# Attention scores of a four-layer graph stack: two projections per group, and row maxima that pass through VectorE and a DMA transpose instead of TensorE

## The chip, the cores and the metric

The kernel runs on 8 NeuronCores of one Trainium2 chip (two dies of four cores). The 128 graphs are split evenly: each core takes 16, and no core talks to another. The metric is the device time of the slowest core in microseconds (us).

## What is computed

Each graph has 128 nodes with 128 features. Four layers follow each other, each with a residual and a layer norm. The change touches the first one, a masked attention with 8 heads of 16 features:

```python
q = split_heads(node_state @ Wq.T)
k = split_heads(node_state @ Wk.T)
v = split_heads(node_state @ Wv.T)
scores = jnp.einsum('bhqd,bhkd->bhqk', q, k) / math.sqrt(HEAD_DIM)
log_adj = jnp.log(adjacency + 1e-06)
scores = scores + log_adj[:, None, :, :]
attn = jax.nn.softmax(scores, axis=-1)
out = jnp.einsum('bhqk,bhkd->bhqd', attn, v)
out = out.transpose(0, 2, 1, 3).reshape(b, n, HIDDEN)
return out @ Wo.T + bo
```

Behind it come a gated graph network (five rounds of `m = h W_l; agg = A^T m; h = GRU(agg, h)` with A = (adj != 0)), a graph convolution with normalised degrees, and a sum over neighbours with a two-layer network. The kernel takes the softmax as exp(score - row maximum) times (adj + 1e-6), divided by its row sum.

## The kernel before

**Groups.** A core works on 4 groups t = 0 to 3 of 4 graphs, so one tile is 128 partitions by 512 columns (`G`, `W`). Two groups share a lane of the attention's buffers (`PAIR`), and all four interleave.

**Order.** Every engine runs a written list, `SCHEDULE`, one string per engine with words such as `maxes:1.4` (step, group, piece). A second table, `BANKS`, says which piece uses which of the 8 PSUM banks, and after which other piece. `take` (L1144) waits on TensorE until the reader of the bank's former content is done. Semaphores carry all other dependences. Engines and queues work strictly in the order of their list, so an instruction that waits holds up everything behind it.

**Attention before.** The 8 heads form 2 sets (`r`) of 4. The host lays the weights of queries and keys out in blocks of 32 rows, 16 of zeros and 16 of a head (`in_blocks`, L1431). `project` (L1215) makes queries and keys for each set: 4 products of 128x512 fp32 per group. ScalarE copies the queries to `qT` (`queries`, L711). ScalarE, or VectorE for group 0, copies the keys to `kT` and adds a row of ones in each block (`keys`, L718 and L954; `one_rows`). `query_rows` (L1240) makes the scores of 4 heads with query rows on the partitions, 16 products with 32 rows of contraction each. `maxes` (L961) takes the maximum of each row, one VectorE instruction per head, into `maxima`, a tile of zeros with one column in 32 in use. `turn_maxima` (L1247, recorded at L1176) turns that on TensorE, 4 products. `lower_queries` (L970) subtracts the result from `qT` on VectorE, over 128x512. The row of ones in the keys then carries the maximum into the second scores. `key_rows` (L1252) makes these, with key rows on the partitions, and `exps` (L733) reads them. `weigh` (VectorE, L976) and `weigh_in_place` (GpSimd, L660) multiply by the adjacency, `attend` (L1259) multiplies by the values, and `turn_heads`, `normalise` (L998), `turn_attended` and `project_out` finish the layer.

**GRU.** A round of a group is: `state_high` (ScalarE) and `state_low` (GpSimd, L668) split the state in two fp16 parts, `turn_state` (L545, SyncE's queue) turns both by one DMA transpose of 128x1024 fp16, `neighbours` (L1334) sums over neighbours, six gate pieces (`gate_parts`, L1300) follow, and ScalarE and VectorE work through `sums_high`, `sums_low`, `hidden_half`, `reset_gate`, `gated`, `before_tanh`, `candidate`, `update_gate`, `old_state`, `renew` and `new_state` (L1094).

**Warm-up.** `warm_up` (L1196) issues products that nobody reads; `WARM_UPS` holds how many each place gets. The first place has 8 and stands ahead of everything else on TensorE.

**Queue of SyncE.** All DMAs are issued by SyncE in its list's order; a wait there holds up the loads behind it.

## Time and profile before

| what | value |
|---|---|
| median of 3 runs | 205.76 us (205.70 to 205.99) |
| the profiled execution, slowest core | 206.18 us |
| its span on core 4, first to last instruction | 204.3 us |
| spans of the 8 cores | 202.2 to 204.3 us |
| granted TensorE clock of the cores, mean | 0.994 to 1.000 |
| busy: TensorE / VectorE / ScalarE / GpSimd | 190.2 / 163.2 / 154.2 / 99.5 us |

The time of an execution is a little longer than the span, here by 1.9 us. "Busy" is time in which an engine works on instructions; a TensorE instruction's end is modelled. In the profile a fp32 product of TensorE appears as two records, as it passes the array twice. A releaser of a wait is inferred from semaphores.

### The profile page before, as it was taken

To read this page: it belongs to the slowest core of one execution; us is meant where nothing else is said; L and a number is where in the kernel's file an instruction comes from. 1 tells how busy PE (TensorE), PEld (TensorE's weight loads), DVE (VectorE), ACT (ScalarE), POOL (GpSimd) and SP (SyncE) were. 2 spreads that over 40 slices of the span, in tenths; PEclk is the share of its full clock that TensorE was granted. 3 is DMA by queue.
4 is the path that set the end of the run, shared out by engine and by line. 5 is a ranking of instruction groups with operands and counts; after the bars stand their busy time and mean duration, and the time that the engine had idled before them with its cause. 6 is when DMAs were issued, how large, how long until landed. Compare 5 with 4: busy or idle time off the path is not lost.

```text
span 204.3 us, 4945 instructions; the slowest of 8 cores (202.2 to 204.3 us)
## 1 busy us (share of the span) xinstructions
PE 190.2 (93%) x1716; PEld 117.7 (58%) x1716; DVE 163.2 (80%) x376; ACT 154.2 (75%) x330; POOL 99.5 (49%) x126
## 2 busy tenths in 40 slices
PE   7999999999999999999999999999998799798861
PEld 2565567777777655565554454544554476676640
DVE  0279999989899898898979998999999965765231
ACT  2127487798968999789898979898869599955631
POOL 6000747572972679744324265136223742787631
PEclk9999999999999999999999999999999999999997
DMA  3739900100140233311562251425110600003110
GB/s 115 216 114 238 300 15 3 51 5 3 25 134 5 51 29 76 55 33 20 103 55 55 50 106 24 79 51 105 23 29 0 56 0 2 0 0 94 41 50 26
DMA packets 27975, 12.44 MB, mean 61 GB/s; under 512 B 21552, under 2 KB 26032, under 8 KB 27952
## 3 DMA queue, kind: packets, MB, share of 16 engines
q1 hardware_dynamic: 27952, 12.14, 27.2%
q8 instruction: 14, 0.23, 0.6%
q14 instruction: 9, 0.07, 0.1%
HBM read 5.85 MB, written 1.05 MB: 34 GB/s over the span
## 4 chain that ended last, share of the span: by engine, by line
PE 71%; DVE 7%; ACT 7%; issue 6%; DMA 4%; POOL 3%; POOLq 0%; DVEq 0%; ACTq 0%; SPq 0%
PE bank L1300 27%; PE bank L1236 9%; PE bank L1220 7%; PE bank L1176 6%; PE bank L1181 5%; DMA hn<-h 4%; PE bank L1269 4%; PE bank L1342 4%; PE bank L1388 3%; PE bank L1200 3%; ACT squares L772 2%; POOL h L671 2%; ACT w_in L691 2%; PE bank L1194 2%; PE bank L1380 2%
## 5 line engine op out<-in xcount | busy, mean ns | idle before, releaser
L1300 PE MATMUL bank<-agg,w_in 128*128 128x512 f16 x180 | 45.2, 379 | 0.0
L671 POOL TENSOR_TENSOR h<-hT,h 128x512 f16<-128x512 f32 x20 | 23.1, 1159 | 44.6 <-ACT h L796 44.4
L1300 PE MATMUL bank<-h,w_hh 128*128 128x512 f16 x180 | 44.8, 379 | 0.0
L666 POOL TENSOR_TENSOR e<-e,adj_eps 128x512 f32<-128x512 f32 x16 | 20.5, 1297 | 26.5 <-ACT adj_eps L709 16.4
L1300 PEld LDWEIGHTS bank<-h,w_hh 128*128 128x128 f16 x180 | 16.8, 98 | 17.8 <-DVE hT L1097 0.5
L1300 PEld LDWEIGHTS bank<-agg,w_in 128*128 128x128 f16 x180 | 16.5, 98 | 17.8 <-issue 2.7
L967 DVE TENSOR_REDUCE maxima<-bank 128x4 f32<-128x512 f32 x32 | 20.6, 680 | 1.9 <-PE bank L1236 1.9
L1077 DVE SCALAR_TENSOR_TENSOR bank<-bank,unscale,hn 128x512 f32<-128x512 f32 x20 | 15.1, 756 | 3.0 <-PE bank L1300 2.6
L1220 PE MATMUL bank<-xT,w_qk 128*128 128x512 f32 x32 | 16.8, 644 | 0.1
L827 ACT ACTIVATE hn<-bank,w_gru 128x512 f32<-128x512 f32 x20 | 13.6, 685 | 3.9 <-DVE bank L1077 3.7
L808 ACT ACTIVATE bank<-bank,b_half,half_unscale 128x512 f32<-128x512 f32 x20 | 14.9, 747 | 1.9 <-PE bank L1300 1.9
L614 POOL TENSOR_TENSOR rstd<-mean_square,power 128x4 f32<-128x4 f32 (+1 forms) x10 | 9.0, 897 | 14.4 <-ACT squares L772 14.4
L814 ACT ACTIVATE t_r<-bank,b_half,half_unscale 128x512 f32<-128x512 f32 x20 | 15.5, 776 | 0.4 <-PE bank L1300 0.2
L1091 DVE SCALAR_TENSOR_TENSOR bank<-bank,hn 128x512 f32<-128x512 f32 x20 | 13.9, 696 | 1.8 <-ACT hn L827 1.6
L821 ACT ACTIVATE bank<-bank,b_half,half_unscale 128x512 f32<-128x512 f32 x20 | 14.9, 744 | 0.5 <-PE bank L1300 0.4
L1062 DVE SCALAR_TENSOR_TENSOR agg<-bank,agg 128x512 f16<-128x512 f32 x20 | 13.7, 683 | 1.8 <-ACT agg L801 1.8
L1069 DVE SCALAR_TENSOR_TENSOR hn<-t_r,bank 128x512 f32<-128x512 f32 x20 | 13.6, 678 | 1.0 <-ACT t_r L814 0.8
L801 ACT ACTIVATE agg<-bank 128x512 f16<-128x512 f32 x20 | 11.9, 593 | 3.1 <-PE bank L1342 3.0
L1097 DVE SCALAR_TENSOR_TENSOR hT<-bank,kept 128x512 f32<-128x512 f32 x20 | 13.7, 687 | 0.4
L796 ACT ACTIVATE h<-hT 128x512 f16<-128x512 f32 x20 | 12.6, 629 | 1.8 <-DVE hT L1097 1.7
L1083 DVE SCALAR_TENSOR_TENSOR kept<-bank,hT 128x512 f32<-128x512 f32 x20 | 13.6, 681 | 0.4 <-ACT bank L821 0.4
L1342 PEld LDWEIGHTS bank<-adj_on,hn 128*128 128x128 f16 x160 | 10.4, 98 | 6.0 <-issue 1.8
(130 smaller groups left out, 402.6 us busy)
## 6 DMA issues: line engine op xcount, KB each, us to landing
xT<-in_x_T SPq DMA_DIRECT2D x4, 256.0 KB, 3.1
x<-in_x SPq DMA_DIRECT2D x4, 256.0 KB, 7.4
adjT<-in_adj_T SPq DMA_DIRECT2D x4, 256.0 KB, 8.5
adj<-in_adj SPq DMA_DIRECT2D x4, 256.0 KB, 6.3
out<-x SPq DMA_DIRECT2D x3, 256.0 KB, 2.6
w_tail<-in_tail SPq DMA_DIRECT2D x1, 457.5 KB, 6.1
w_gru<-in_gru SPq DMA_DIRECT2D x1, 387.0 KB, 7.0
w_l<-in_L_weight_T SPq DMA_DIRECT2D x1, 320.0 KB, 5.2
```

What stands on the lines that cost most here:

```text
L666: pool.tensor_tensor(ev, ev, adj_eps[t % PAIR][:], ALU.mult).then_inc(prob_sb[1].sem, 1)
L671: pool.tensor_tensor(h16[t % LANES][:, 1, cols], hT[t][:, cols], h16[t % LANES][:, 0, cols], ALU.subtract).then_inc(hlo_sb[t], 1)
L808: act.activation(half, half, ACT.Identity, scale=half_unscale[:, l:l + 1], bias=b_half[:, 2:3]).then_inc(half_sb[t].sem, 1)
L814: act.activation(t_r[t % LANES][:, cols], place("r", t, s)[:, 0:CW], ACT.Tanh, scale=half_unscale[:, l:l + 1], bias=b_half[:, 0:1]).then_i ...
L821: act.activation(gate, gate, ACT.Tanh, scale=half_unscale[:, l:l + 1], bias=b_half[:, 1:2]).then_inc(z_sb[t].sem, 1)
L967: dve.tensor_reduce(maxima[t % PAIR][:, r, :, j, 0], by_graph(place("s", t, h)[:]), AX_X, ALU.max).then_inc(max_sb.sem, 1)
L1077: dve.scalar_tensor_tensor(inner, inner, unscale[:, l:l + 1], cand[t % LANES][:, cols], ALU.mult, ALU.add).then_inc(pre_sb[t].sem, 1)
L1091: dve.scalar_tensor_tensor(gate, gate, 1.0, cand[t % LANES][:, cols], ALU.subtract, ALU.mult).then_inc(new_sb[t].sem, 1)
L1220: pe.matmul(dst[:], w_qk[r][:, which * P:(which + 1) * P], xT[t % PAIR][:], start=True, stop=True).then_inc(qk_ps.sem, 1)
L1236: ins = pe.matmul(d[:, cols], held[t % PAIR][r][rows, cols], moving[t % PAIR][r][rows, cols], start=True, stop=True)
L1300: ins = pe.matmul(dst[:, 0:CW], w(a)[:, cols], state(b), start=(start and n == 0), stop=(stop and n == 2))
L1342: ins = pe.matmul(dst[:, g * P:(g + 1) * P], hn16[t % LANES][:, a, at], adj_on[t][:, at], start=(a == 0), stop=(a == 1))
```

## The change

1. `project` makes one product for all queries and one for all keys of a group. A block of 32 rows now holds two heads, one of each set. `keys` multiplies the keys by `of_set`, a column of 0 and 1, once per set, so that the other head of a block falls out. `make_sets` on VectorE makes `of_set`; `one_rows` goes.
2. `maxes` writes into a small tile `greatest`. `split_maxima` cuts each maximum into three bf16 parts with four small VectorE instructions. `turn_parts` turns them by a DMA transpose of 128x512 bf16. `lower_rows` multiplies them by a tile of -1 and adds the product onto the second scores in PSUM. `turn_maxima` and `lower_queries` go.
3. The first `warm_up` has 10 products instead of 8, and stands behind the first scores.
4. `centre_tail` uses other forms of the same arithmetic, with one instruction fewer.
5. `SCHEDULE` and `BANKS` are written anew for all engines.

```diff
-WARM_UPS = (8, 2, 1, 2, 2, 2, 2, 4, 2, 2,)
+WARM_UPS = (10, 2, 1, 2, 2, 2, 2, 4, 2, 2,)
...
+        load_turned:0 load_qk_weights:0 load_attention_weights:0 load_gru_weights:0 load_turned:1 load_group:0
+        load_tail_weights:0 turn_parts:0 load_adj:0 load_group:1 turn_parts:0.1 load_turned:2 load_group:3 turn_parts:1
...
+            def turn_parts(t, r):
+                sp.wait_ge(parts_sb.sem, parts_sb.after(t, r + 1))
+                if t >= PAIR:
+                    sp.wait_ge(st_ps.sem, st_ps.after(t - PAIR, r + 1))
+                sp.dma_start_transpose(part_rows[t % PAIR][r][:],
+                                       parts[t % PAIR][r][:].rearrange("p g j w -> p (g j w)")).then_inc(part_rows_sb[r][t].sem, 16)
...
-            def queries(t, r):
+            def queries(t, _):
...
+                act.activation(qT[t % PAIR][:], place("qk", t, 0)[:], ACT.Copy,
...
-                act.activation(kT[t % PAIR][r][:], place("qk", t, 2 * r + 1)[:], ACT.Identity,
-                               bias=one_rows[:]).then_inc(k_sb[t], 1)
+                act.activation(kT[t % PAIR][r][:], place("qk", t, 1)[:], ACT.Copy,
+                               scale=of_set[:, r:r + 1]).then_inc(k_sb[t], 1)
...
-                link(dve.tensor_scalar(tail_means[:], tail_means[:], 1.0 / P, None, ALU.mult))
...
-            def lower_queries(t, r):
-                dve.wait_ge(m_ps.sem, m_ps.after(t, r + 1))
-                dve.tensor_tensor(qT[t % PAIR][r][:], qT[t % PAIR][r][:], place("m", t, r)[:],
-                                  ALU.subtract).then_inc(lower_sb.sem, 1)
+            def split_maxima(t, r):
+                top, rest, part = (a[t % PAIR][r] for a in (greatest, left_over, parts))
...
+                link(dve.scalar_tensor_tensor(part[:, :, :, 0], top[:], 1.0, top[:], ALU.mult, ALU.max))
+                dve.scalar_tensor_tensor(rest[:], top[:], 1.0, part[:, :, :, 0], ALU.mult, ALU.subtract)
+                link(dve.scalar_tensor_tensor(part[:, :, :, 1], top[:], 1.0, part[:, :, :, 0], ALU.mult, ALU.subtract))
+                dve.scalar_tensor_tensor(part[:, :, :, 2], rest[:], 1.0, part[:, :, :, 1], ALU.mult,
+                                         ALU.subtract).then_inc(parts_sb.sem, 1)
...
-            def project(t, i):
-                r, which = divmod(i, 2)
-                dst = take("qk", t, i)
-                pe.wait_ge(wqk_loaded[r], 16)
+            def project(t, which):
+                dst = take("qk", t, which)
+                pe.wait_ge(wqk_loaded, 16)
...
+            def scores(dst, held, moving, more):
+                for g in range(G):
+                    cols = slice(g * P, (g + 1) * P)
+                    for j, d in enumerate(dst):
+                        ins = pe.matmul(d[:, cols], held[block_of(j), cols], moving[block_of(j), cols],
+                                        start=not more or g == 0, stop=not more)
+                return ins
...
+            def lower_rows(t, r):
+                pe.wait_ge(minus_made, 1)
+                pe.wait_ge(part_rows_sb[r][t].sem, part_rows_sb[r][t].after(t))
+                for j in range(SET):
+                    ins = pe.matmul(place("st", t, r * SET + j)[:], minus_ones[block_of(j)],
+                                    part_rows[t % PAIR][r][block_of(j)].rearrange("p g n -> p (g n)"), start=False, stop=True)
+                ins.then_inc(st_ps.sem, 1)
```

**What moves on TensorE, at the start.** TensorE's first rows before; `warm_tile` marks the unread products, `kT_0,qT_0` the first scores of set 0, `ident,maxima` the turned maxima, `qT_0,kT_0` the second scores:

```order
L1200 MATMUL bank<-warm_tile 128x512 x8
L1220 MATMUL bank<-xT,w_qk 128x512 x3
L1236 MATMUL bank<-kT_0,qT_0 128x128 x16
L1220 MATMUL bank<-xT,w_qk 128x512
L1181 MATMUL bank<-w_att,xT 128x128 x4
L1200 MATMUL bank<-warm_tile 128x512 x2
L1176 MATMUL bank<-ident,maxima 128x128 x4
L1236 MATMUL bank<-kT_1,qT_1 128x128 x16
L1236 MATMUL bank<-qT_0,kT_0 128x128 x16
```

The same place in the changed kernel, where `part_rows_0,minus_ones` is `lower_rows`:

```order
L1232 MATMUL bank<-xT,w_qk 128x512 x2
L1249 MATMUL bank<-kT_0,qT 128x128 x16
L1213 MATMUL bank<-warm_tile 128x512 x10
L1249 MATMUL bank<-kT_1,qT 128x128 x16
L1213 MATMUL bank<-warm_tile 128x512 x2
L1232 MATMUL bank<-xT,w_qk 128x512 x2
L1207 MATMUL bank<-w_gru,w_l 128x384
L1249 MATMUL bank<-qT,kT_0 128x128 x16
L1271 MATMUL bank<-part_rows_0,minus_ones 128x512 x4
```

The first scores come straight behind two projections; the unread products, the projections of group 1 and one weight product stand between the first and the second scores.

**What moves on VectorE, in the last GRU round of group 3.** VectorE before, from the low part of its sums (`agg16_3`) to its new state (`hT3`); the rows with `x0` to `x2` are the last layers of the other groups:

```order
L1097 SCALAR_TENSOR_TENSOR hT2<-bank4,kept2 128x512
L1062 SCALAR_TENSOR_TENSOR agg16_3<-bank0,agg16_3 128x512
L1106 SCALAR_TENSOR_TENSOR x2<-bank4,w_tail,x2 128x128 x4
L1018 BN_STATS stats1_2<-x2 128x6 x4
L1021 BN_AGGR mean_var1_2<-stats1_2 128x2 x4
L1028 SCALAR_TENSOR_TENSOR shift1_2<-mean_var1_2,rstd1_2 128x4
L1116 SCALAR_TENSOR_TENSOR x1<-bank0,dis1,x1 128x128 x4
L1069 SCALAR_TENSOR_TENSOR hn16_3<-t_r3,bank3 128x512
L1077 SCALAR_TENSOR_TENSOR bank3<-bank3,unscale,hn16_3 128x512
L1116 SCALAR_TENSOR_TENSOR x2<-bank0,dis2,x2 128x128 x4
L1083 SCALAR_TENSOR_TENSOR kept3<-bank5,hT3 128x512
L1091 SCALAR_TENSOR_TENSOR bank5<-bank5,hn16_3 128x512
```

The same place in the changed kernel:

```order
L1075 SCALAR_TENSOR_TENSOR agg16_3<-bank0,agg16_3 128x512
L1104 SCALAR_TENSOR_TENSOR bank4<-bank4,hn16_2 128x512
L1041 SCALAR_TENSOR_TENSOR shift1_1<-mean_var1_1,rstd1_1 128x4
L1110 SCALAR_TENSOR_TENSOR hT2<-bank4,kept2 128x512
L1129 SCALAR_TENSOR_TENSOR x0<-bank6,dis0,x0 128x128 x4
L1119 SCALAR_TENSOR_TENSOR x2<-bank2,w_tail,x2 128x128 x4
L1031 BN_STATS stats1_2<-x2 128x6 x4
L1034 BN_AGGR mean_var1_2<-stats1_2 128x2 x4
L1082 SCALAR_TENSOR_TENSOR hn16_3<-t_r3,bank7 128x512
L1090 SCALAR_TENSOR_TENSOR bank0<-bank0,unscale,hn16_3 128x512
L1041 SCALAR_TENSOR_TENSOR shift1_2<-mean_var1_2,rstd1_2 128x4
L1129 SCALAR_TENSOR_TENSOR x1<-bank6,dis1,x1 128x128 x4
```

Group 3's sums now come ahead of group 2's last new state. The second layer's residual of group 2 (`x2<-bank..,dis2`) and the last residual of group 0 have moved from ahead of `hT3` to behind it.

## Rows read from the trace of the kernel before

**Rows 1.** Page: busy time, share of the span, instructions, by engine.
```profile
PE 190.2 (93%) x1716; PEld 117.7 (58%) x1716; DVE 163.2 (80%) x376; ACT 154.2 (75%) x330; POOL 99.5 (49%) x126
```
**Rows 2.** Chain of waits, pieces in order of time: start us, us, what.
```profile
27.38 0.59 PE bank L1176 x4
...
35.42 0.86 PE bank L1220 x2
...
41.82 1.10 PE bank L1236 x32
...
140.38 4.54 DMA hn<-h
```
**Rows 3.** Who waited for whom, VectorE, 10 to 145 us: total us, times, longest.
```profile
DVE maxima L967 <- PE bank L1236: 1.9, 3, 0.9
DVE bank L1091 <- ACT hn L827: 1.6, 6, 0.4
DVE agg L1062 <- ACT agg L801: 1.4, 2, 0.9
DVE bank L1077 <- PE bank L1300: 1.0, 3, 0.5
DVE x L1010 <- PE bank L1181: 1.0, 2, 0.5
```
**Rows 4.** Busy time of each engine in three stretches. Behind the commas: PE, PEld, DVE, ACT, POOL, clock.
```profile
15.00:60.00 45.00, 44.77 (x680) 32.04 (x675) 42.73 (x114) 34.51 (x67) 25.59 (x29) 1.00 0.32 89
60.00:90.00 30.00, 30.00 (x325) 19.18 (x323) 26.57 (x59) 27.23 (x53) 19.17 (x22) 1.00 0.22 38
90.00:131.00 41.00, 40.95 (x246) 20.69 (x245) 37.52 (x66) 36.09 (x61) 16.84 (x17) 1.00 0.40 65
```
**Rows 5.** Groups of instructions by line and shape: count, busy us, mean ns.
```profile
L973 DVE TENSOR_TENSOR qT<-qT,bank 128x512 f32<-128x512 f32 x8 | 5.4, 678 | 0.1
L715 ACT ACTIVATE qT<-bank 128x512 f32<-128x512 f32 x8 | 4.7, 596 | 6.9 <-PE bank L1220 6.6
```
**Rows 6.** Timeline of VectorE, small instructions that wait for each other.
```profile
27.15 0.15 DVE L879 TENSOR_SCALAR b_half<-w_gru 128x1 f32<-128x1 f32 x1
27.21 0.15 DVE L880 TENSOR_TENSOR b_half<-w_gru 128x2 f32<-128x2 f32 x1
27.40 0.17 DVE L881 TENSOR_SCALAR b_half<-b_half 128x2 f32<-128x2 f32 x1
```
**Rows 7.** Timeline of the start: the first products, maxima and exponentials.
```profile
1.52 3.60 PE L1200 MATMUL bank<-warm_tile 128*128 128x512 bf16 x8 [1.52 <-DVE warm_tile L871]
5.18 3.89 PE L1220 MATMUL bank<-xT,w_qk 128*128 128x512 f32 x6
10.52 2.48 DVE L967 TENSOR_REDUCE maxima<-bank 128x4 f32<-128x512 f32 x4 [0.91 <-PE bank L1236]
15.93 1.09 ACT L740 ACTIVATE e<-bank 128x512 f32<-128x512 f32 x2 [2.47 <-PE bank L1236]
20.57 0.68 DVE L985 SCALAR_TENSOR_TENSOR e<-adjT,bank 128x512 f32<-128x512 f32 x1
```
**Rows 8.** SyncE's queue: when a load was issued; the third waits for the first.
```profile
0.80 0.40 SPq L518 DMA_DIRECT2D xT<-in_x_T  x1
1.26 0.89 SPq L531 DMA_DIRECT2D w_qk<-in_qk  x2
3.65 0.33 SPq L540 DMA_DIRECT2D w_att<-in_att  x1
```
**Rows 9.** The tile hn: the GRU's DMA transposes, and issue to landing.
```profile
DMA to landing us min/median/max: 3.1/3.1/4.5
```
**Rows 10.** Timeline of VectorE in group 3's last GRU round, first and last instruction.
```profile
163.66 0.69 DVE L1062 SCALAR_TENSOR_TENSOR agg<-bank,agg 128x512 f16<-128x512 f32 x1 [0.43 <-ACT agg L801]
...
174.03 1.13 DVE L1116 SCALAR_TENSOR_TENSOR x<-bank,dis,x 128x128 f32<-128x128 f32 x4 [0.75 <-PE bank L1181]
...
176.39 0.68 DVE L1124 TENSOR_TENSOR x<-bank,x 128x512 f32<-128x512 f32 x1
176.99 0.68 DVE L1097 SCALAR_TENSOR_TENSOR hT<-bank,kept 128x512 f32<-128x512 f32 x1
```

More of the change, by code:

```diff
@@ L42 @@
 ROWS = P // SET
+PARTS = 3
 BY_POOL = 2
@@ L141 @@
-        norm1_last:3 add_last:1 norm1_last:3.1 add_second:3 add_last:2 norm2_last:3 add_second:3.1 add_last:3
-        norm2_last:3.1 norm_and_finish:3 add_last:3.1 norm_and_finish:3.1
+        make_ones:0 make_sets:0 make_warm_tile:0 keys:0 make_ones:0.1 keys:0.1 maxes:0 maxes:0.1 maxes:0.2 maxes:0.3
+        make_ones_row:0 split_maxima:0 maxes:0.4 maxes:0.5 maxes:0.6 maxes:0.7 split_maxima:0.1 centre_tail:0 maxes:1
+        weigh:0 weigh:0.1 maxes:1.1 maxes:1.2 maxes:1.3 split_maxima:1 tail_consts:0 weight_range:0 maxes:1.4 weigh:0.2
@@ L359, in gnn_stack @@
         xT = per(PAIR, "xT", [P, W])
-        qT = [per(SETS, f"qT{lane}_", [P, W]) for lane in range(PAIR)]
+        qT = per(PAIR, "qT", [P, W])
         kT = [per(SETS, f"kT{lane}_", [P, W]) for lane in range(PAIR)]
         v1 = per(PAIR, "v1", [P, G, HEADS, vw])
-        maxima = per(PAIR, "maxima", [P, SETS, G, SET, ROWS])
+        greatest = [per(SETS, f"greatest{lane}_", [P, G, SET]) for lane in range(PAIR)]
+        left_over = [per(SETS, f"left_over{lane}_", [P, G, SET]) for lane in range(PAIR)]
+        parts = [per(SETS, f"parts{lane}_", [P, G, SET, ROWS], BF16) for lane in range(PAIR)]
+        part_rows = [per(SETS, f"part_rows{lane}_", [P, G, P], BF16) for lane in range(PAIR)]
         e = per(SETS, "e", [P, SET, W])
@@ L598, in make_blank @@
             def make_blank(t, lane):
-                pool.memset(maxima[lane][:], 0.0).then_inc(blank_made, 1)
+                for r in range(SETS):
+                    pool.memset(parts[lane][r][:], 0.0).then_inc(blank_made, 1)
             def inverse_deviation(t, i):
@@ L1227, in project_values, with block_of @@
                 per_graph(dst, cut(xT[t % PAIR]), lambda g: wv[:], v_ps)
-            def scores(dst, t, first, held, moving, done):
-                r, first = divmod(first, SET)
+            def block_of(j):
+                return slice(j * ROWS, (j + 1) * ROWS)
+            def scores(dst, held, moving, more):
                 for g in range(G):
                     cols = slice(g * P, (g + 1) * P)
-                    for n, d in enumerate(dst):
-                        rows = slice((first + n) * ROWS, (first + n + 1) * ROWS)
-                        ins = pe.matmul(d[:, cols], held[t % PAIR][r][rows, cols], moving[t % PAIR][r][rows, cols],
-                                        start=True, stop=True)
-                ins.then_inc(done.sem, 1)
@@ L1240, in query_rows @@
-            def query_rows(t, i):
-                h = i * AT_ONCE
-                dst = [take("s", t, h + n) for n in range(AT_ONCE)]
-                pe.wait_ge(q_sb.sem, q_sb.after(t, h // SET + 1))
-                pe.wait_ge(k_sb[t], h // SET + 1)
-                scores(dst, t, h, qT, kT, s_ps)
-            def turn_maxima(t, r):
-                dst = take("m", t, r)
-                pe.wait_ge(max_sb.sem, max_sb.after(t, (r + 1) * SET))
-                turn(dst, lambda g: maxima[t % PAIR][:, r, g].rearrange("p j w -> p (j w)"), m_ps)
@@ L1252, in key_rows @@
-            def key_rows(t, i):
-                h = i * AT_ONCE
-                dst = [take("st", t, h + n) for n in range(AT_ONCE)]
-                pe.wait_ge(lower_sb.sem, lower_sb.after(t, h // SET + 1))
-                scores(dst, t, h, kT, qT, st_ps)
+                    for j, d in enumerate(dst):
+                        ins = pe.matmul(d[:, cols], held[block_of(j), cols], moving[block_of(j), cols],
+                                        start=not more or g == 0, stop=not more)
+                return ins
@@ new lines, in query_rows, with key_rows @@
+            def query_rows(t, r):
+                dst = [take("s", t, r * SET + j) for j in range(SET)]
+                pe.wait_ge(q_sb.sem, q_sb.after(t))
+                pe.wait_ge(k_sb[t], r + 1)
+                scores(dst, qT[t % PAIR], kT[t % PAIR][r], False).then_inc(s_ps.sem, 1)
+            def key_rows(t, r):
+                dst = [take("st", t, r * SET + j) for j in range(SET)]
+                pe.wait_ge(q_sb.sem, q_sb.after(t))
+                pe.wait_ge(k_sb[t], r + 1)
+                scores(dst, kT[t % PAIR][r], qT[t % PAIR], True)
```

378 lines of the change are left out of this document (183 added, 195 removed).

## The prediction

> **What bounds the kernel.** I read the page first. TensorE is busy for 190.2 of 204.3 us, VectorE for 163.2, ScalarE for 154.2 [rows 1]. A busy TensorE can still be one that has merely filled its time, so I read the chain of waits next. From 15 us to 131 us its pieces lie on TensorE almost without a break, for instance a projection of 0.86 us at 35.42 and a turn of maxima of 0.59 us at 27.38 [rows 2]. The table by stretch says the same: TensorE is busy for 44.77 of 45 us, then 30.00 of 30, then 40.95 of 41 [rows 4]. But VectorE stands close behind. It is busy for 42.73, 26.57 and 37.52 us in these stretches, so over 116 us it has only 9.2 us to spare [rows 4]. That is the second bound, and it decides what a relief of TensorE is worth. Last I read whom VectorE waited for from 10 to 145 us. Three waits name TensorE: 1.9 us in front of the maxima, 1.0 us in the GRU and 1.0 us at the attention's residual, 3.9 us together. ScalarE is named for 1.6 and 1.4 us in the two largest others [rows 3]. I expect the change to touch the first kind only.
>
> **TensorE's work.** Eight of 16 projections go, at 0.86 us each [rows 2]: -6.9 us. The eight turns of maxima go, at 0.59 us [rows 2]: -4.7 us. Eight `lower_rows` come, of 4 bf16 products of 512 columns. No row shows such a product with 32 rows of contraction. The nearest are the first unread products, 8 in 3.60 us, so 0.45 us each at the half clock of 1.2 GHz [rows 7], hence 0.22 us at 2.4 GHz. If the four run one after the other, a set costs 0.9 us; if they run side by side, 0.22 us and a tail. The second scores have the same shape of contraction, 16 products of two passes each, and take 1.10 us for 32 records [rows 2]. That is 0.034 us a record. A pass of 512 columns takes 0.43 us, so 128 columns are 0.11 us, and about three of four run together. I take 0.3 us: +2.4 us, bound +7.2. Two more unread products are +0.4 us at full clock, +0.9 at half. The sum is **-8.8 us**, at worst -3.5.
>
> **VectorE's work.** Eight lowerings over 128x512 go: -5.4 us [rows 5]. Eight `split_maxima` come, of four instructions over 16 columns with two waits for the instruction ahead. Small neighbours start 0.06 us apart when they don't wait, 0.19 us when they do, and last 0.15 to 0.17 us [rows 6]. So 0.19 + 0.06 + 0.19 + 0.17 = 0.6 us, times 8: +4.8 us. `centre_tail` loses an instruction of about 0.2 us. `make_sets` and two small fills run before the first keys, when VectorE has nothing to do until 8 us (its first maxima start at 10.52 [rows 7]). The sum is **-0.8 us**. At 0.4 us a split, with no waits inside, it would be -2.4 us, at 0.8 us it would be +0.8 us; I take 0.6, as the rows are of this very kind.
>
> **ScalarE, GpSimd.** Four of 8 copies of queries go, at 0.596 us [rows 5]: -2.4 us on an engine that is not the bound. GpSimd fills a smaller tile at the start and loses five small fills. I count both at nothing: VectorE's work hides them.
>
> **SyncE's queue and the new wait.** The road from the last maximum of a set to its second scores was a turn of 0.59 us and a lowering of 0.68 us, 1.3 us [rows 2, 5]. Now it is a split of 0.6 us and a DMA transpose. The GRU's transposes, of twice the size, land 3.1 us after issue, and 4.5 us after issue at most [rows 9]; from the end of the producing instruction the chain shows 4.54 us [rows 2]. Half the size bounds this between 2.3 and 4.5 us; I take 3.7, as a landing hardly shrinks with size. So a set is ready 3.0 us later than before. Behind a waiting `turn_parts` on SyncE stand loads, among them `load_turned:2`, needed by the projections of group 2, which come behind both sets of group 0, and `load_group`; nobody waits for them at once. Behind a waiting `lower_rows` stands all of TensorE. This costs nothing if TensorE has 3 us of other work between the scores and `lower_rows`. For the first set the order gives it 12 unread products, one set of scores, two projections, one weight product of 384 columns and the second scores, 0.22 x 12 + 1.1 + 1.7 + 0.65 + 1.1 = 7.2 us, against 2.5 (maxima) + 0.6 + 3.7 = 6.8 us.
>
> **The start.** The queue of SyncE issued the load of weights that waits for `xT` at 3.65 us [rows 8], so `xT` was there; with the queries' and keys' weights now one load, the first projection can start near 4.0 us instead of 5.18 [rows 7]. But nothing has warmed TensorE, so its two projections run at 1.2 GHz, 1.7 us each, to 7.5 us. The keys take 0.68 us, as a lowering of the same size does [rows 5]; the first scores take twice 1.1 us at half clock and end near 10.4 us, where the first maxima start now [rows 7]. The splits end at 13.8, the parts land at 17.5, and the first exponential starts at **17.9 us instead of 15.93** [rows 7]. VectorE's first `weigh`, at 20.57 us [rows 7], loses nothing by it: VectorE has the other maxima and a split to do until 16.9 us and then `centre_tail`, and the third exponential, which `weigh` needs, ends near 19.6 us. I take 0 for the start, with ends of -1.4 and +2.0 us.
>
> **The end.** In group 3's last round VectorE goes from 163.66 to 176.99 us, and a residual of 1.13 us and one of 0.68 us lie in between [rows 10] that the change puts behind it. I take 0, since they must still be done and the last chain of norms is as long as before; the ends are -1.8 and +1.8 us.
>
> **The sum.** TensorE loses more than VectorE can use. Of VectorE's 3.9 us of waits for TensorE I let three quarters vanish, since order alone leaves some, so -2.9 us; with its own -0.8 us this is **-3.7 us**. The profiled execution took 206.18 us, so 202.5. The median of the runs shown is 0.4 us lower, so the forecast is **202.1 us**.
>
> **Rivals.**
> (A) *The transposes come too late, and the kernel gets slower.* The place is TensorE at `lower_rows`, which in six of eight sets follows its `key_rows` at once. For it speaks the first set above, with 0.4 us of room, and large loads on the same queue. Against it speaks that later sets have whole groups' work around them. It decides when the eight waits add up to more than the 8.8 us that TensorE gained, 1.1 us each. At 1.5 us each the kernel loses 12.0 - 8.8 = 3.2 us: 209.0 us. The Trainium skill ("VectorE: DVE Perf Modes", the three transpose paths) speaks against the change as well: it gives 1309 ns for a 128x128 bf16 block by DMA against 390 ns on TensorE, and advises TensorE where the result may lie in PSUM. By its figures four blocks would be an estimated 5.2 us, 1.5 us over the 3.7 taken. The trace disagrees in part: eight blocks land in 3.1 us [rows 9].
> (B) *VectorE is the bound already.* Then only its own 0.8 us count: 205.0 us. For it: in the first stretch it idles for just 2.3 of 45 us [rows 4]. The same comes out if the four products of `lower_rows` don't overlap. In this case some outcomes lie within the noise.
> (C) *Everything works, and the end too.* All 3.9 us of waits, 0.8 us of work and 1.8 us in the last round: -6.5 us, so 199.3 us.
>
> **Chances.** Forecast 0.47, A 0.20, B 0.15, C 0.18. A measurement of this kernel tells about 0.2% (0.4 us) from no change. Faster by more: the forecast, C and two thirds of B, 0.75. Within 0.2%: 0.06. Slower: 0.19. The range from 199.0 to 206.4 us takes in the forecast with the ends of the start, C down to its value, and B; it leaves out A.
>
> **What would show it.** Right: the projections at half their busy time; `lower_rows` at 0.3 us a set on the chain of waits; a split at 0.6 us; VectorE's waits for TensorE between 10 and 145 us at 1 us instead of 3.9; the first exponential near 18 us. Wrong: TensorE waiting for the DMA of `part_rows` by more than 1 us in total (A), TensorE with idle time but VectorE without, at the old total (B), or a last round shorter by 2 us (C). A lasting half clock of TensorE after 12 us would break the forecast of the start.

## The result, and the profile after

The changed kernel takes **210.8 us** (median of 4 runs, 208.98 to 211.84) where the kernel before, on the same chip, takes 205.7 (205.45 to 205.99). The ratio is 1.024, with an interval of 1.016 to 1.032. The forecast was 202.1 us and the range ended at 206.4; the change is slower by 5 us.

Four lines from the page of the profiled execution of the changed kernel, whose span is 209.8 us on core 0: the busy time of each engine, TensorE's busy tenths and its granted clock in 40 slices, and the chain of waits by engine.

```profile
PE 186.7 (89%) x1702; PEld 116.5 (56%) x1702; DVE 167.4 (80%) x401; ACT 152.6 (73%) x326; POOL 98.9 (47%) x123
PE   2899879798689999999999999799999996999980
PEclk9999999999958999999999999999999999999998
PE 45%; ACT 8%; DMA 8%; POOL 6%; DVE 5%; issue 4%; POOLq 0%; DVEq 0%; ACTq 0%; SPq 0%
```

TensorE works 3.5 us less than before, VectorE 4.2 us more [rows 1]. Part of TensorE's time here is a stretch at half clock (below); on core 7, which has none, it is busy for 181.9 us, some 8 us less than the 189.0 to 190.3 of before. Only 45% of the chain lies on TensorE.

Busy time by stretch, changed kernel, with the same columns as [rows 4].

```profile
15.00:60.00 45.00, 38.40 (x615) 28.04 (x614) 40.73 (x122) 31.79 (x61) 21.66 (x22) 0.98 0.42 78
60.00:90.00 30.00, 28.88 (x373) 19.66 (x370) 27.08 (x62) 22.21 (x45) 18.12 (x19) 0.92 0.34 63
90.00:131.00 41.00, 41.00 (x258) 21.88 (x257) 37.88 (x68) 37.13 (x64) 20.82 (x21) 1.00 0.33 59
```

From 15 to 60 us TensorE now idles for 6.6 us instead of 0.2, and VectorE for 4.3 instead of 2.3. In this stretch all of TensorE's relief has become idle time, and no engine is full. After 90 us the two kernels look alike.

Who waited for whom, changed kernel: four rows for VectorE between 10 and 145 us, three for TensorE over the span (total us, times, longest).

```profile
DVE greatest L973 <- PE bank L1249: 2.9, 5, 1.2
DVE agg L1075 <- ACT agg L805: 2.2, 3, 1.0
DVE r_sum L1009 <- PE bank L1189: 0.6, 1, 0.6
DVE bank L1090 <- PE bank L1316: 0.5, 1, 0.5
PE bank L1271 <- DMA part_rows<-parts: 1.6, 2, 1.3
PE bank L1207 <- DVE greatest L973: 1.1, 1, 1.1
PE bank L1249 <- DVE kT L967: 1.0, 1, 1.0
```

VectorE's wait in front of the maxima grew from 1.9 us [rows 3] to 2.9, and its three waits that name TensorE add up to 4.0 us, where before they were 3.9. TensorE waits for the transposed parts, but only 1.6 us here (0.4 to 4.0 us over the eight cores); the other losses are spread over waits that name other things.

The split, one row for each of its four instructions (count: duration ns min/median/max, first and last start us).

```profile
L983 DVE SCALAR_TENSOR_TENSOR parts<-greatest x8: 208/228/1168, 13.7 to 73.5; 128x16 bf16<-128x16 f32 x8
L984 DVE SCALAR_TENSOR_TENSOR left_over<-greatest,parts x8: 184/186/186, 14.9 to 73.8; 128x16 f32<-128x16 f32 x8
L985 DVE SCALAR_TENSOR_TENSOR parts<-greatest,parts x8: 221/223/228, 15.0 to 73.9; 128x16 bf16<-128x16 f32 x8
L986 DVE SCALAR_TENSOR_TENSOR parts<-left_over,parts x8: 228/230/1140, 15.2 to 74.1; 128x16 bf16<-128x16 f32 x8
```

The medians add up to 0.87 us a split where I took 0.6, and two instructions last 1.1 us. The timeline of the start shows when the first of these ran.

```profile
4.12 3.78 PE L1232 MATMUL bank<-xT,w_qk 128*128 128x512 f32 x4 [4.12 <-DMA w_qk<-in_qk]
10.95 3.60 PE L1213 MATMUL bank<-warm_tile 128*128 128x512 bf16 x10
13.50 1.27 POOL L639 TENSOR_TENSOR x<-x,w_att 128x512 f32<-128x512 f32 x1 [9.41 <-DMA adjT<-in_adj_T]
13.68 1.17 DVE L983 SCALAR_TENSOR_TENSOR parts<-greatest 128x16 bf16<-128x16 f32 x1
15.50 1.31 SPq L560 DMA_TRANSPOSE part_rows<-parts  x1
19.48 0.39 PE L1271 MATMUL bank<-part_rows,minus_ones 32*128 32x512 bf16 x4
19.91 0.60 ACT L744 ACTIVATE e<-bank 128x512 f32<-128x512 f32 x1 [0.26 <-PE bank L1271]
```

An addition on GpSimd (L639, 1.27 us) began 0.18 us ahead of the first split instruction, and that one then lasted 1.17 us. From the end of the last maximum at 13.6 us to the transpose's issue are 1.9 us. The first exponential stands at 19.91 us: I had said 17.9, and before it was 15.93 [rows 7].

The held instruction is not what made it late. The first line is the landing of this transpose, 2.6 us after its issue at 15.50, so at 18.1 us and 1.4 us ahead of `lower_rows`; the second is that of all eight. The other two are the start of core 7.

```profile
DMA to landing us min/median/max: 2.6/2.6/2.6
DMA to landing us min/median/max: 2.4/2.5/5.8
10.01 2.33 PE L1213 MATMUL bank<-warm_tile 128*128 128x512 bf16 x10
17.71 1.09 ACT L744 ACTIVATE e<-bank 128x512 f32<-128x512 f32 x2 [0.26 <-PE bank L1271]
```

On core 0 the ten unread products take 3.60 us, on core 7 2.33, and on both TensorE's products then follow each other without a gap up to `lower_rows`. The first exponential starts at 17.3 to 17.7 us on the four cores with 2.33 us, and at 19.4 to 19.9 us on the four with 3.3 to 3.6; one of these, core 3 (19.45 us), had no held instruction in its first split.

The cores differ later too. Three spans with the mean granted clock, and TensorE's busy time and clock from 60 to 65 us on core 0 and on core 1 (columns as in [rows 4]):

```profile
core 0: 209.8 us, clock 0.980
core 1: 206.5 us, clock 0.995
core 7: 205.0 us, clock 0.995
60.00:65.00 5.00, 5.00 (x96) 4.44 (x96) 4.45 (x12) 0.87 (x2) 3.08 (x4) 0.53 0.29 56
60.00:65.00 5.00, 4.76 (x132) 4.07 (x131) 4.80 (x15) 2.52 (x6) 1.81 (x3) 1.00 0.41 81
```

On core 0 the clock stood at half (1.2 GHz) for nearly 7 us from 57.9 us on, after a stretch in which TensorE was busy for 2.00 of 4 us. On core 1, whose first exponential is as late, it stayed full (2.4 GHz) there, and its span is 3.3 us shorter.

Last, the two landmarks of the span: first and last start of `attend`, and of the GRU's `neighbours`, in the kernel before (L1269, L1342) and in the changed one (L1285, L1358).

```profile
L1269 PE MATMUL bank<-e,v x256: 272/273/298, 24.3 to 83.1; 128*32 128x128 f32 x128
L1342 PE MATMUL bank<-adj_on,hn x160: 216/219/219, 59.6 to 162.8; 128*128 128x128 f16 x160
```

```profile
L1285 PE MATMUL bank<-e,v x256: 269/273/422, 30.9 to 85.2; 128*32 128x128 f32 x128
L1358 PE MATMUL bank<-adj_on,hn x160: 216/219/219, 70.4 to 167.4; 128*128 128x128 f16 x160
```

The first `attend` comes 6.6 us later and the first GRU product 10.8 us later; the last `attend` only 2.1 us later, the last `neighbours` 4.6. The lateness is there by 70 us.

### The profile page after: what moved, and what is told of

It reads as the page before. It is cut to its first block, busy times and chain, and to the rows that moved or that the text cites. A ratio compares the mean times of both kernels' runs of the same rounds, so it can differ in the third digit from the quotient of the medians.

```text
span 209.8 us, 4919 instructions; the slowest of 8 cores (204.4 to 209.8 us)
## 1 busy us (share of the span) xinstructions
PE 186.7 (89%) x1702; PEld 116.5 (56%) x1702; DVE 167.4 (80%) x401; ACT 152.6 (73%) x326; POOL 98.9 (47%) x123
## 4 chain that ended last, share of the span: by engine, by line
PE 45%; ACT 8%; DMA 8%; POOL 6%; DVE 5%; issue 4%; POOLq 0%; DVEq 0%; ACTq 0%; SPq 0%
PE bank L1316 24%; DMA hn<-h 6%; PE bank L1194 4%; PE bank L1404 4%; PE bank L1358 3%; POOL h L675 3%; PE bank L1396 3%; PE bank L1189 2%; PE bank L1249 2%; DMA part_rows<-parts 2%; PE bank L1213 2%; PE bank L1285 1%; POOL e L670 1%; POOL rstd L618 1%; DVE greatest L973 1%
## 5 line engine op out<-in xcount | busy, mean ns | idle before, releaser
L973 DVE TENSOR_REDUCE greatest<-bank 128x4 f32<-128x512 f32 x32 | 20.3, 682 | 2.9 <-PE bank L1249 2.9
L1075 DVE SCALAR_TENSOR_TENSOR agg<-bank,agg 128x512 f16<-128x512 f32 x20 | 13.6, 682 | 2.2 <-ACT agg L805 2.2
L1082 DVE SCALAR_TENSOR_TENSOR hn<-t_r,bank 128x512 f32<-128x512 f32 x20 | 13.6, 681 | 2.1 <-ACT t_r L818 2.0
L1358 PE MATMUL bank<-adj_on,hn 128*128 128x128 f16 x160 | 12.2, 219 | 1.7 <-DMA hn<-h 1.7
L1096 DVE SCALAR_TENSOR_TENSOR kept<-bank,hT 128x512 f32<-128x512 f32 x20 | 13.6, 681 | 0.1
L1358 PEld LDWEIGHTS bank<-adj_on,hn 128*128 128x128 f16 x160 | 10.4, 98 | 5.7 <-issue 2.9
```

What stands on the lines that cost most here:

```text
L973: dve.tensor_reduce(greatest[t % PAIR][r][:, :, j], by_graph(place("s", t, h)[:]), AX_X, ALU.max).then_inc(max_sb.sem, 1)
L1358: ins = pe.matmul(dst[:, g * P:(g + 1) * P], hn16[t % LANES][:, a, at], adj_on[t][:, at], start=(a == 0), stop=(a == 1))
```

## The experiments

Each kernel ran beside the kernel before on the same chip (206 to 207 us), so ratios are compared. Theories at the outset: **S**, the split on VectorE is the loss; **O**, the new order is; **C**, TensorE's clock is, which fell to half (1.2 GHz) on six of eight cores between 55 and 65 us, after TensorE had idled; and **W**, that the wait for the transposes is. Where the text below says "at full clock", it takes the mean span of those cores, over all the runs of a kernel, whose mean granted clock was 0.994 or more: 203.2 to 203.4 us for the kernel before, and 204.4 for the changed kernel (10 of 32 spans). Its 20 spans with a clock below 0.988 have a mean of 207.4 us.

**e1, the maxima not split.** A softmax doesn't change when one number is taken from a whole row of scores, so the maximum need not be exact. Here it is written once, rounded to bf16.

```diff
-dve.tensor_reduce(greatest[t % PAIR][r][:, :, j], ...)
+dve.tensor_reduce(parts[t % PAIR][r][:, :, j, 0], ...)
-split_maxima, and in turn_parts: sp.wait_ge(parts_sb.sem, ...)
+in turn_parts: sp.wait_ge(max_sb.sem, max_sb.after(t, (r + 1) * SET))
```

> The changed kernel with the split taken away: each maximum is written as one bf16 number straight into the blank tile, so the 32 small VectorE instructions of the split go and the DMA transpose follows the fourth maximum. (A softmax doesn't depend on what is subtracted from a whole row.) Theory S (the split is the loss: it takes 0.87 us a set instead of the 0.6 I took, and some of its instructions last over 1 us beside a GpSimd instruction): 8 x 0.87 = 7 us of VectorE's work and about 2 us of such lengthening go, VectorE is the bound in the attention, so 204 us or less, and VectorE busy near 158 us. Theory O (the new order is the loss): 1 to 2 us better than the changed kernel, near 209 us, with the gaps of TensorE in the attention still there. Theory C (the clock of TensorE is the loss): near 208 us, and cores whose clock falls are still 3 us longer than the others.

Measured: 204.85 us, ratio 0.994 (0.991 to 0.998). Without the split the change is a small gain. The split is worth 2.9% of the time, 5.9 us. At full clock it is 3.5 us (200.9 against 204.4), and clocks below 0.988 have become rare: 12 of 72 spans. This run's own trace prices the start: cores 0 and 1, whose first exponential comes at 19.7 and 19.8 us, end at 202.0 and 201.9, and the four others with a clock of 0.996 or more, at 17.4 to 17.6 us, end at 199.5 to 200.3.

**e2, TensorE kept busy.** Two unread products ahead of each of the 16 pieces of scores.

```diff
 dst = [take("s", t, r * SET + j) for j in range(SET)]
+for _ in range(2):
+    pe.matmul(by_graph(dst[0][:]), warm_tile[:], ..., start=True, stop=True)
```

> The changed kernel with two more unread products of 512 columns ahead of each of the 16 score pieces, issued once the piece's banks are free and before it waits for queries or keys, so that they fall into TensorE's idle time where there is some. They cost up to 16 x 2 x 0.22 = 7 us of TensorE's work, of the 6.6 us that it idles between 15 and 60 us. Theory C (clock): no core falls to half clock in the attention, all spans at 204 to 206 us, the time near 207 us. Theories S and O: the fastest cores don't change or get longer by 1 to 3 us, and the time stays at 210 us or grows.

Measured: 211.2 us, ratio 1.026 (1.022 to 1.030). The cores of this run (span, mean granted clock):

```profile
core 0: 210.1 us, clock 0.994
core 1: 207.6 us, clock 1.000
core 2: 210.3 us, clock 0.990
```

In the changed kernel core 0 stood at 0.980. The clock came back nearly whole and the time didn't move. Either the clock was no loss, or the products cost what it gave back. The spans speak for the second: at full clock e2 takes 207.6 us, 3.2 more than the changed kernel. e1 had a low clock as well (0.92 from 15 to 60 us on core 4) and was fast, so C is not the whole cause, but e2 doesn't clear it of a part.

**e3, no wait for the transposes.** `lower_rows` reads a constant tile of zeros (the maxima are not subtracted); split and transposes run as before, and TensorE doesn't wait for them.

```diff
-pe.wait_ge(part_rows_sb[r][t].sem, part_rows_sb[r][t].after(t))
-pe.matmul(..., part_rows[t % PAIR][r][block_of(j)]..., start=False, stop=True)
+pe.matmul(..., nothing[block_of(j)]..., start=False, stop=True)
```

> The changed kernel in which lower_rows multiplies a constant tile of zeros, so it no longer waits for the DMA transpose; split and transposes still run, but nothing is subtracted from the scores. It leaves out the subtraction of the maxima. Theory W (the longer road through the DMA is the loss): the time falls to 206 us or below, since exponentials no longer wait for transposes (6 us of a road). Theories S, O and C: under 1.5 us better, since only 1.6 us of TensorE's waits name this transpose.

Measured: 207.5 us, ratio 1.008 (1.006 to 1.011). The wait is worth 1.5%, 3.3 us, and 1.7 us of loss remain without it. At full clock the difference is 0.4 us (204.0 against 204.4), so most of the 3.3 us lies on cores whose clock had fallen.

**e4, the old order.** The changed arithmetic with the lists and banks of the kernel before; `lower_rows` behind its `key_rows`, `split_maxima` behind the last maximum of a set, three words moved so that no two engines wait for each other.

```diff
-project:0 project:0.1 query_rows:0 warm_up:0 query_rows:0.1 ...
+warm_up:0 project:0.0 project:0.1 query_rows:0.0 ...
```

> The changed arithmetic (two projections, split, DMA transposes, subtraction in PSUM) in the order of the kernel before, on all engines: each split right behind the fourth maximum, each transposed part subtracted right behind the second scores (for the first set behind the projections of group 1), first unread products (8) at the start; projections, queries and keys of group 2 moved a little, because one tile of queries now serves both sets. Theory O (order): at or below the kernel before, 203 to 206 us. Theories S and W (the mechanism itself costs): 208 us or more. Theory C: as S, with cores split by clock.

Measured: 219.3 us, ratio 1.065 (1.062 to 1.068). O falls: with this arithmetic the new order is no loss, it saves 8.5 us against the old one. Part of that is again the clock: from 15 to 45 us it was 0.83 on all eight cores in e4 and 1.00 in the changed kernel.

**e5, e1 and e3 together.** Maxima written once, `lower_rows` from zeros (not subtracted).

> Both suspects gone at once: the maximum is written once and not split, and the lowering products read constant zeros, so TensorE waits for no transposed DMA (the maxima aren't subtracted from the second scores). Against the changed kernel (210.8 us) the first alone gave -5.9 and the second alone -3.3. If these are two separate losses (VectorE's time, and the road through the transpose), they add up: 201.5 us. If they are one wait, opened by either, then 204.5 to 205 us as with the direct maxima alone.

Measured: 203.7 us, ratio 0.989 (0.986 to 0.993). The two don't quite add up: with the split out of the way the wait is worth at most 1.2 us (204.85 to 203.7; by the ratio of e15 below, nothing).

**e6, the split's time alone.** e1, and the four instructions run where they stood, from a constant into a tile nobody reads.

```diff
+spare = [per(SETS, f"spare{lane}_", [P, G, SET, ROWS], BF16) for lane in range(PAIR)]
+split_maxima: top, rest, part = (a[t % PAIR][r] for a in (greatest, left_over, spare)), no wait for the maxima
```

> The maximum is written once and goes straight to the transpose, and the four instructions of the split stand where they stood on VectorE, with the same shapes, but read a constant tile and write a tile that nobody reads. Theory V (the loss is the split's time on VectorE, 8 x 0.87 us and what GpSimd adds): 210 us, as the changed kernel. Theory L (the loss is the split's part of the road from the last maximum to the transposed rows): 205 us, as with the direct maxima. In between, the shares are read off.

Measured: 207.8 us, ratio 1.010 (1.007 to 1.014). Against e1 the time on VectorE costs 3.0 us (5.8 us more busy). The 3.0 us up to the changed kernel come with the split's length on the road from the last maximum to the transpose. Both theories hold, about half each in the median. At full clock (200.9, 203.8, 204.4 us) the time on VectorE is 2.9 us and the length 0.6: the rest of what the length costs goes with the lower clock that follows it, below 0.988 in 5 of 32 spans here and in 20 of 32 in the changed kernel.

**e7, warm at the start.** e1 with 8 unread products ahead of the projections and 4 in the later place, instead of none and 10, with 2 behind.

```diff
-project:0 project:0.1 query_rows:0 warm_up:0 ...
+warm_up:0 project:0 project:0.1 query_rows:0 ...
-WARM_UPS = (10, 2, ...
+WARM_UPS = (8, 4, ...
```

> As the direct maxima (204.85 us), but eight unread products stand ahead of the projections, as in the kernel before, and four in the later place, in place of ten and two there. If the cold start counts (the projections ran from 4.12 to 7.90 us at half clock in the changed kernel, with kT at 8.8): projections end some 1.8 us sooner, and 203.2 us. If the start has slack up to the first exponential, which waits for the transposes and for VectorE: 204.8 us.

Measured: 205.1 us, ratio 0.996 (0.993 to 0.999), as e1 within the intervals. But the start did not get earlier: the projections now begin near 6.0 us, behind the unread products, and no longer at 4.1, and the first exponential comes at 17.4 to 18.7 us, where e1 has 17.4 to 19.8. So e7 doesn't tell what a warmer start is worth; the cores of e1 do, with some 2 us.

**e8, a meeting with GpSimd, by itself.** A piece behind the changed kernel's end: four forms of VectorE instruction, first with GpSimd at rest, then beside 16 operations of GpSimd on 128x512 tiles.

```diff
+for i in range(16):
+    dve.scalar_tensor_tensor(m_o[:, 0, i], m_a[:], 1.0, m_b[:], ALU.mult, ALU.subtract)
+for i in range(16, 32):
+    dve.tensor_scalar(m_o[:, 0, i], m_a[:], 1.0, None, ALU.add)
 ...
+for _ in range(8):
+    link(pool.tensor_tensor(m_w[:], m_p[:], m_q[:], ALU.add))
```

> The changed kernel, with a piece behind its end that measures by itself: 16 split instructions (two SBUF inputs, 128x16), 16 additions of a constant (one SBUF input, 128x16), 8 maxima of 128x512 from PSUM and 8 products of an SBUF and a PSUM tile (128x16), once with GpSimd at rest and once while GpSimd adds and multiplies tiles of 128x512. If a running GpSimd operation holds VectorE back: the first two forms last 0.2 us at rest and each one that meets GpSimd up to 1 us; the maxima from PSUM stay at 0.68 us. If the lengthened ones in the changed kernel had another cause (a semaphore, a bank): all forms last as long in both stretches.

The rows of each form on core 3. L1170 and L1174 ran at rest; L1180 to L1186 beside GpSimd, whose operations are the last row and 8 more of the same length up to 237.1 us.

```profile
L1170 DVE SCALAR_TENSOR_TENSOR m_o<-m_a,m_b x16: 154/162/164, 207.2 to 208.4; 128x16 f32<-128x16 f32 x16
L1174 DVE TENSOR_REDUCE m_o<-bank x8: 675/676/680, 209.7 to 213.9; 128x4 f32<-128x512 f32 x8
L1180 DVE SCALAR_TENSOR_TENSOR m_o<-m_a,m_b x16: 160/164/1247, 215.6 to 222.3; 128x16 f32<-128x16 f32 x16
L1182 DVE TENSOR_SCALAR m_o<-m_a x16: 159/161/1245, 222.4 to 227.8; 128x16 f32<-128x16 f32 x16
L1184 DVE TENSOR_REDUCE m_o<-bank x8: 675/675/678, 227.9 to 232.1; 128x4 f32<-128x512 f32 x8
L1186 DVE SCALAR_TENSOR_TENSOR m_o<-m_a,bank x8: 154/156/156, 232.7 to 233.3; 128x16 f32<-128x16 f32 x8
L701 POOL TENSOR_TENSOR m_w<-m_p,m_q x8: 1259/1262/1302, 215.6 to 225.0; 128x512 f32<-128x512 f32 x8
```

An instruction of 0.16 us with both inputs, or its one input and its output, in SBUF lasts up to 1.25 us beside GpSimd: about as long as GpSimd's operation. Most still last 0.16 us, as the medians show. A maximum from PSUM and a product with one input in PSUM are not touched. From first to last start the 16 of L1180 take 6.7 us, those of L1170 1.2.

**e9, the projections twice.** In the changed kernel each of the 8 projections runs twice into its bank.

```diff
 pe.matmul(dst[:], w_qk[:, which * P:(which + 1) * P], xT[t % PAIR][:], start=True, stop=True)
+pe.matmul(dst[:], w_qk[:, which * P:(which + 1) * P], xT[t % PAIR][:], start=True, stop=True)
```

> The changed kernel with each of its eight projections run twice into the same bank, so that TensorE has back the eight full products that the change took away (8 x 0.86 = 6.9 us). If TensorE's time is what the attention stage waits for: 217 us (all of it). If TensorE idles there because the road through VectorE and the transposes is the bound, the products fill the idle time: 211 to 213 us, and the granted clock falls less.

Measured: 211.9 us, ratio 1.023 (1.017 to 1.029), where the changed kernel has 1.024. TensorE's 6.9 us more in the projections don't show in the time. They are not free, though: at full clock e9 takes 207.6 us, 3.2 more than the changed kernel, and its first exponential comes at 20.7 to 22.0 us. The clock pays that back: no core of the profiled run is below 0.987, against 0.979 in the changed kernel.

**e10 to e12, the relief alone, in the kernel before.** e10 makes the second set's projections from a constant bf16 tile, so that this set's queries and keys are constants. e11 lowers 16 of 512 columns and leaves the maxima in the other queries. e12 does both.

```diff
+if i > 1:
+    pe.matmul(dst[:], warm_tile[:, 0:P], warm_tile[:], start=True, stop=True).then_inc(qk_ps.sem, 1)
+    return
-dve.tensor_tensor(qT[t % PAIR][r][:], qT[t % PAIR][r][:], place("m", t, r)[:], ALU.subtract)
+dve.tensor_tensor(qT[t % PAIR][r][:, 0:16], qT[t % PAIR][r][:, 0:16], place("m", t, r)[:, 0:16], ALU.subtract)
```

> The kernel before, with the projections of the second set of each group (8 in all) made from a constant bf16 tile, about 0.64 us shorter each, 5.1 us of TensorE's time; queries and keys of that set are then constants and the output is not the reference's. All else stays, the order and the lowering on VectorE too. My prediction took it that less TensorE work pays only what VectorE waits for TensorE, three quarters of 3.9 us for 8.8 us of work, so 1.7 us here: 204.3 us. If TensorE is the bound in the attention stage, as its 44.8 busy us of 45 say: 201 us.

> The kernel before, with the lowering on VectorE cut from 512 columns to 16 (8 x some 0.5 us = 4.2 us less of VectorE's time, and the road from maximum to second scores 0.5 us shorter); the maxima are not subtracted from the rest of the queries. If VectorE is the bound there, as I took it in the prediction: 202 us. If TensorE is, or both in turn: 204 to 206 us.

> Both cuts together in the kernel before: what the change takes away, without anything that it adds, in the order of before. By my prediction's sum (1.7 for TensorE, 4.2 for VectorE): 200 us. If each engine hides the other's gain until both are relieved, each cut alone gives 1 us or less and both together 4 to 6 us, 200 to 202 us. If the fixed order gives nothing back: 205 us.

Measured: e10 207.3 us, ratio 1.000 (0.997 to 1.004); e11 206.8 us, 1.000 (0.997 to 1.003); e12 206.1 us, 0.995 (0.992 to 0.997). The stretch from 15 to 60 us in e10, e11 and e12, in this order:

```profile
15.00:60.00 45.00, 42.79 (x661) 30.55 (x656) 43.31 (x117) 35.53 (x69) 26.42 (x32) 1.00 0.29 75
```

```profile
15.00:60.00 45.00, 44.77 (x682) 32.10 (x676) 40.48 (x113) 34.39 (x67) 25.44 (x29) 1.00 0.33 88
```

```profile
15.00:60.00 45.00, 42.77 (x681) 31.21 (x677) 41.69 (x117) 35.40 (x69) 26.43 (x32) 1.00 0.32 87
```

What each engine is relieved of turns into its own idle time (TensorE 44.77 to 42.79, VectorE 42.73 to 40.48). Even both at once give 1.1 us. (On the slowest core of e10, with a clock of 0.987, TensorE is busy for 187.1 us, 3.1 less than before; on cores 2 and 3, with clocks of 0.994 or more in both kernels, it fell by 5.5 and 5.0, about what I had reckoned.)

**e13, e14, the length of the road in the kernel before.** e13 does the lowering in full, but into a tile nobody reads; the second scores wait for queries and keys only (nothing is subtracted). e14 changes no work of an engine, and lets the second scores wait for a small copy issued behind each lowering.

```diff
-pe.wait_ge(lower_sb.sem, lower_sb.after(t, h // SET + 1))
+e13: pe.wait_ge(q_sb.sem, q_sb.after(t, h // SET + 1)); pe.wait_ge(k_sb[t], h // SET + 1)
+e14: pe.wait_ge(late_in, 16 * (SETS * t + h // SET + 1))
+e14, SyncE: sp.wait_ge(lower_sb.sem, lower_sb.after(t, r + 1)); sp.dma_start(late_tile[...], warm_tile[:, 0:SET * G])
```

> The kernel before with the lowering done in full on VectorE, but written to a tile of its own that nobody reads, so that the second scores wait for the queries and keys alone (the maxima are turned as before, and not subtracted). No engine has less work; only the step from the turned maxima through VectorE to the second scores is gone. If the road's length sets the attention stage of the kernel before: 2 us or more faster, 204 us or less. If the road is hidden there behind other work in the order: no change.

> The kernel before with its road made longer by one transfer: behind each lowering SyncE issues a copy of 4 KB in SBUF, and the second scores wait for it (about 2.4 us each, 8 of them), with all engines' work and the order as they were. If the order of before has room for a longer road: 207 us. If each of the eight waits is paid on the path, as in the old order with the changed arithmetic (219.3 us): 215 to 225 us. That would say that the change's loss is in the road, and that its new order wins back only part.

Measured: e13 206.9 us, ratio 0.998 (0.996 to 1.000); e14 215.3 us, ratio 1.038 (1.033 to 1.043). The tile of e14's copies on core 3 (its issues, who waited for it, and the landing):

```profile
L552 SPq DMA_DIRECT2D late_tile<-warm_tile x8: 465/476/521, 13.5 to 77.6; - x8
  PE bank L1238: 4.0, 3
DMA to landing us min/median/max: 1.7/1.7/4.4
```

Each copy makes the road 1.7 us longer or more; TensorE waits for it by name 4.0 us, and the kernel loses 7.8 us (3.8%). The copies also stand in SyncE's queue ahead of loads, but the only other DMA that TensorE waited for on this core is `hn`, 1.6 us as against 1.5 before. A road shorter by 0.7 us gives nothing. The order of before hides just the road that it has.

**e15, e1 again, five rounds.**

> The direct maxima once more, with five rounds: 0.6% faster than the kernel before, as in the first measurement (204.85 us beside 206.06). If that was chance: no difference.

Measured: 204.8 us, ratio 0.989 (0.985 to 0.993). Together with e1: 0.6 to 1.1% faster than the kernel before. The two medians are the same (204.85 and 204.83 us); what differs is the kernel before beside them, 206.06 and 207.26 us, the second with clocks of 0.98 to 0.99 on cores 4 to 7 in most runs. It is the version that beats both. Its landmarks (in e1, core 4):

```profile
L1275 PE MATMUL bank<-e,v x256: 272/273/422, 26.6 to 78.5; 128*32 128x128 f32 x128
L1348 PE MATMUL bank<-adj_on,hn x160: 216/219/230, 63.8 to 159.8; 128*128 128x128 f16 x160
```

Attention ends 4.6 us sooner than before, but the GRU begins 4.2 us later, and of the 4.6 us only 3.0 are left at its last `neighbours` and 2.2 in the span (202.1 against 204.3). Most of the 4.2 us is core 4's clock, 0.77 from 45 to 60 us: on core 2, with a first exponential as early and a full clock, the GRU begins at 60.6 us and the span is 199.5 us.

## Why the prediction was wrong

The account, from ratios on 206 us: everything but the split and the wait, in the new order, -2.2 us (e5); the wait, +1.1 (e1 minus e5); the split's time on VectorE, +3.2 (e6 minus e1); its length on the road, +2.8 (changed kernel minus e6). The sum, +4.9, is the measured loss by the way it is built, so it tests nothing; with e15's ratio in place of e1's the wait is 0.0 and the split's time +4.3, and the interval of the changed kernel alone is 1.7 us to each side. At full clock the whole change costs some 1 us (204.4 against 203.2 to 203.4). The rest of its 5 us is seen on cores whose clock fell.

- **The step that failed first is the sum**: "Of VectorE's 3.9 us of waits for TensorE I let three quarters vanish", -2.9 us, and with it the premise that less work on a busy engine shortens the stage. None vanished: the waits were 4.0 us in the changed kernel. TensorE's relief itself was sized right (-8.8 forecast, some -8 on core 7). e10 shows 5 us less on TensorE worth nothing in the kernel before, and e11 that 4.1 us less on VectorE are worth nothing. TensorE at 44.77 of 45 us had filled its time; I wrote that this can be so and then argued from busy time all the same. The attention stage is a loop (scores, maxima, second scores, exponentials, `attend`, bank free again) in which every engine's order was fitted to the others.
- **VectorE's work**: the removed lowerings were sized right (5.4 us), and cutting 4.1 us of them brings nothing (e11). The split was mis-sized: 0.87 us instead of 0.6, so +6.9 us instead of +4.8, and on core 0 two instructions 1.8 us longer beside GpSimd. That a small instruction can be held up was nowhere in the sum. And added work does count: 3.0 us in e6 for 5.8 us of busy time. So VectorE's work is worth something in the new order and nothing in the old one.
- **The road**: I priced it at +3.0 us a set and let it cost nothing, "if TensorE has 3 us of other work". TensorE's own wait is small, 1.6 us on core 0, so rival A as I told it, with its bound of 1.1 us a wait, isn't what the waits show. Its sign, more than 1 us in total, did show, on four of eight cores, and its direction was right, with chance 0.20: e14 loses 7.8 us where TensorE's named waits are 4.0, and e3 gets back 3.3 us where they are 1.6. The named wait doesn't rank the cores either: core 4 has 4.0 us of it and a span of 205.8, core 2 has 0.9 and 209.5. The landing itself was taken too long, 3.7 us for a median of 2.5 (2.4 to 5.8).
- **The start**: it was put at 0, with an end of +2.0 us. The first exponential came at 19.91 us on core 0 against 17.9, and at 17.3 to 17.7 us on four other cores, so the forecast of the path held there. Where it missed, the term was the unread products, priced at 0.22 us each for full clock: ten took 3.60 us. It was not the split held by GpSimd, as the parts had landed 1.4 us ahead of their use. And a late start isn't hidden: some 2 us at the end in e1.
- **The clock after 55 us** was in no term. It follows TensorE's idle time, and core 0 ends 3.3 us behind core 1, which is as late at the start and keeps its clock. No run changed the clock alone, so how much of these 3.3 us is the clock's own stays open.
- **`lower_rows`**: 0.39 us a set for 0.3. Four products of 32 rows do run side by side.
- **Rival B** (VectorE is the bound, 205.0 us) comes nearest to what the version without the split does, 204.85. That is chance, as e11 shows that VectorE isn't the bound of the kernel before.
- **The transpose by DMA**: the Trainium skill ("VectorE: DVE Perf Modes", Rules for kernel authors) advises TensorE for a transpose whose result may lie in PSUM. The trace gives 2.4 to 5.8 us from issue to landing for the parts, against 0.59 us on TensorE [rows 2]. By that rule the change's trade is a bad one. e14 agrees for the old order, where a road longer by one transfer costs 7.8 us; e1, which keeps the DMA transpose in the new order and beats the kernel before, doesn't.

Open: why the changed kernel's GRU begins so late is explained only in part. On core 1, with a full clock, `neighbours:0` starts at 67.2 us, on core 0 at 70.4, and before at 58.3 to 59.7; its place in the lists was not tried. What the clock costs by itself was not tried either. Nor were the two projections put into the kernel before as they stand in the change, since its row of ones needs the rows that they fill.

## What to carry to other kernels

In a kernel whose order is fitted by hand, an engine at 99% says nothing about the worth of its work: cut the cost in the old kernel, by cheaper data, before building the change. Whatever stands between two engines' halves of a loop counts by its length: ask for its longest case, and count a transfer in full unless an experiment shows the room for it. Compare cores of the same granted clock before you call work free or a wait harmless: the clock fell behind idle time of TensorE here (0.980 on core 0), and was higher again where products filled that time (0.987 to 1.000 in e2 and e9), so that these products look free. And ask first whether an exact value is needed: the split of the maxima served a precision that the softmax throws away.

## What the runs showed of the hardware

Small VectorE instructions that work in SBUF alone can last about as long as the GpSimd operation they meet: up to 1.25 us instead of 0.16 (e8), 1.17 instead of 0.23 in the changed kernel. Instructions with an input in PSUM don't, and GpSimd's own operations stay between 1.26 and 1.30 us. The Trainium skill ("SBUF — State Buffer", two separate sides) says that VectorE, in an instruction with two SBUF inputs, and GpSimd share a pair of ports, and that whoever starts first holds it for the whole instruction; e8's rows for two SBUF inputs (up to 1.25 us beside operations of 1.26) agree. The removed lowering read a bank in PSUM and never showed this; the split that took its place did. So moving work from 512 columns with PSUM to 16 columns in SBUF saved nothing here: 0.68 us became 0.87 over four instructions, and 1.8 where one of them was held.
